# First loads on two queues, and the row table loaded in two parts

**Profiler page.** One profiled execution on the slowest core, in us unless ns is written; L12 is line 12 of the kernel. 1 busy time (PEld: TensorE's weight loads), 2 busy tenths in 40 slices (PEclk: granted clock), 3 DMA queues, 4 the chain that ended last, 5 costly groups with the idle time before them and its releaser, 6 DMA issues.

```text
span 575.1 us, 9352 instructions; the slowest of 8 cores (573.1 to 575.1 us)
## 1 busy us (share of the span) xinstructions
PE 381.1 (66%) x3044; PEld 268.5 (47%) x3044; DVE 414.1 (72%) x970; ACT 275.2 (48%) x743; POOL 243.2 (42%) x213
## 2 busy tenths in 40 slices
PE   0200485257895663878778787879787879796855
PEld 0100451145792431465546464647474647473644
DVE  0799884633214749798989888888989888989842
ACT  0221310024342211657585858485858485858572
POOL 0634311420400217474747473737373737464600
PEclk9999999986797756879897979897989897989887
DMA  6995000000000000000041004000400050000000
GB/s 153 326 329 183 2 1 0 0 1 1 2 0 0 1 0 0 2 1 1 2 137 52 2 2 156 34 2 0 166 24 2 2 186 5 0 2 2 1 2 9
DMA packets 3587, 25.70 MB, mean 45 GB/s; under 512 B 747, under 2 KB 1876, under 8 KB 2388
## 3 DMA queue, kind: packets, MB, share of 16 engines
q1 hardware_dynamic: 3540, 25.11, 13.4%
HBM read 24.98 MB, written 0.13 MB: 44 GB/s over the span
## 4 chain that ended last, share of the span: by engine, by line
DVE 27%; issue 24%; PE 20%; POOL 9%; ACT 1%; DVEq 0%; POOLq 0%; ACTq 0%
DVE arena L1519 5%; DVE arena L1462 3%; DVE arena L1540 3%; DVE ss L1550 3%; PE pC L818 3%; DVE ss L1545 3%; DVE mx L1498 2%; POOL arena L634 2%; POOL arena L640 2%; PE pD L996 2%; PE pC L935 2%; PE pA L964 2%; DVE arena L1509 1%; PE pC L945 1%; PE pB L973 1%
## 5 line engine op out<-in xcount | busy, mean ns | idle before, releaser
L648 POOL TENSOR_TENSOR arena<-arena,RT 128x512 f32<-128x512 f32 x24 | 37.9, 1580 | 58.6 <-issue 53.3
L1026 PE MATMUL pB<-ident_sb,arena 128*128 128x128 f32 x96 | 24.7, 407 | 43.9 <-DVE arena L1533 43.9
L1230 ACT ACTIVATE arena<-pB,nm,rn 128x128 f32<-128x128 f32 x96 | 42.4, 462 | 14.0 <-DVE nm L1502 14.0
L1533 DVE TENSOR_TENSOR arena<-arena,rsum 128x512 f32<-128x512 f32 x48 | 45.9, 956 | 1.6
L165 POOL TENSOR_TENSOR N<-N,minus_half 128x1 f32<-128x1 f32 x14 | 7.7, 549 | 85.4 <-DVE N L158 61.5
L1026 PEld LDWEIGHTS pB<-ident_sb,arena 128*128 128x128 f32 x96 | 15.8, 201 | 57.3 <-DVE arena L1533 57.3
L1230 ACT ACTIVATE arena<-pA,nm,rn 128x128 f32<-128x128 f32 x96 | 42.5, 472 | 0.0
L1462 DVE TENSOR_TENSOR arena<-arena,RT 128x256 f32<-128x256 f32 x48 | 42.4, 922 | 0.0
L1198 ACT COPY arena<-pC 128x512 f32<-128x512 f32 x24 | 14.1, 585 | 48.0 <-PE pC L1103 32.3
L880 PE MATMUL pC<-arena 128*16 128x8 f32 x256 | 7.0, 174 | 43.1 <-DVE arena L1602 43.1
L634 POOL TENSOR_TENSOR arena<-arena 128x512 f32<-128x512 f32 x24 | 30.7, 1279 | 6.7 <-DVE arena L1462 5.9
(11 more groups left out here) (327 smaller groups left out, 1192.0 us busy)
## 6 DMA issues: line engine op xcount, KB each, us to landing
WL<-w_l SPq DMA_DIRECT2D x6, 2624.0 KB, 11.5
arena<-mw SPq DMA_DIRECT2D x2, 2048.0 KB, 17.2
W<-w SPq DMA_DIRECT2D x1, 1540.0 KB
R<-r SPq DMA_DIRECT2D x1, 906.5 KB
RT<-scales SPq DMA_DIRECT2D x1, 768.0 KB
W<-w SPq DMA_DIRECT2D x1, 398.0 KB
B<-l_b SPq DMA_DIRECT2D x1, 384.0 KB
X<-x SPq DMA_DIRECT2D x1, 128.0 KB, 2.6
```

The lines of the kernel that those rows point to most:

```text
L648: pool.tensor_tensor(by_head(rc[:, 0, eight(j)]), by_head(qk[:, 0, eight(j)]), RT[:, unit(n)[1], 0, :].unsqueeze(1).to_broadcast([T, NH // ...
L1026: ins = pe.transpose(group(g)[:, 128 * i:128 * i + 128], prob[:, 4 * g + i, :], ident[:])
L1230: ins = act.activation(prob[:, 4 * g + i, :], group(g)[:, 128 * i:128 * i + 128], ACT.Exp, bias=nm[:, h:h + 1], scale=rn[:, n % 2, 0, h:h ...
L1533: dve.tensor_tensor(prob[:, 4 * g:4 * g + 4, :], prob[:, 4 * g:4 * g + 4, :], rsum[:, in_group(g)].unsqueeze(2).to_broadcast([T, 4, T]), A ...
```

**Timings so far.**

| | before |
|---|---|
| time, median of 3 runs | 577.21 us (577.20 to 577.92) |
| the profiled execution, slowest core | span 575.1 us |
| spans of the 8 cores | 573.1 to 575.1 us |
| busy: PE, DVE, ACT, POOL | 381.1, 414.1, 275.2, 243.2 us |
| bytes moved by transfers | 25.70 MB, of which 14.24 MB in the first 60 us |

**Computes.**

```python
x = x + tanh(g_xattn[0]) * L0_xattn(layernorm(x), ctx, ...)   # the block around the change
x = x + tanh(g_ffn[0])   * L0_moe(layernorm(x), ...)
x = x + tanh(g_xattn[1]) * L1_xattn(layernorm(x), ctx, ...)
x = x + tanh(g_ffn[1])   * L1_six_layers(layernorm(x), ...)

def L0_xattn(x_text, x_vision, ...):
    ...                                           # scores, top 32 of 72+, softmax -> attn_mean
    c_t = attn_mean @ (x_vision @ Wv)
    x = layernorm(x_text) * g_norm_in + b_norm_in
    scale_in, shift_in = split(c_t @ W_film_in + b_film_in)
    x = x * (1 + mod_gate * scale_in) + mod_gate * shift_in
    y = s4d(x, log_dt, A_re, A_im, C_re, C_im, D_skip)
    ...

def s4d(x, log_dt, A_re, A_im, C_re, C_im, D_skip):
    dt = exp(log_dt); dtA = dt[:, None] * A       # A = A_re + i A_im, C likewise
    dC = C * (exp(dtA) - 1) / A
    K = 2 * einsum('dn,dnl->dl', dC, exp(dtA[:, :, None] * arange(L))).real
    ...                                           # convolution with K by an FFT, + x * D_skip
```

**Patch.** The row table is laid out anew, with what the setup needs (277 of 1,813 columns, 138.5 of 906.5 KB) first. SP loads it in two parts; the second has a semaphore of its own, which POOL awaits before stage 2 of the attention and DVE before stage 3. X, the context CX, `ident` and the text mask `tm8` are issued by ACT, ahead of its first wait; on SP the first weights lead. `ld_first` still counts seven transfers.

```diff
-R0_AT, R0_ALL = offsets(("g_in", D), ("b_in", D), ("g_ffn", D), ("b_ffn", D), ("g_out", D), ("b_out", D), ("b2", D), ("film", 4 * D),
-                        ("br", NE), ("bo", D), ("gates", 4), ("mod", 1), ("log_dt", D), ("dskip", D), ("experts", NE))
+R0_AT, R0_ALL = offsets(("gates", 4), ("mod", 1), ("log_dt", D), ("dskip", D), ("experts", NE), ("br", NE),
+                        ("g_in", D), ("b_in", D), ("g_ffn", D), ("b_ffn", D), ("g_out", D), ("b_out", D), ("b2", D), ("film", 4 * D), ("bo", D))
+R0_FIRST = R0_AT["g_in"][0]
@@ sync
-            sp.dma_start(X[:], a["x"].rearrange("b t d -> t b d")).then_inc(s_x, 16)
+            sp.dma_start(W0[:, 0:W0_FIRST], a["w0"][:, 0:W0_FIRST]).then_inc(ld_first, 16)
+            sp.dma_start(R0[:, 0:R0_FIRST], a["r0"][0:R0_FIRST].partition_broadcast(128)).then_inc(ld_first, 16)
             sp.dma_start(CO[:], a["cols"]).then_inc(ld_first, 16)
-            sp.dma_start(R0[:], a["r0"].partition_broadcast(128)).then_inc(ld_first, 16)
-            sp.dma_start(W0[:, 0:W0_FIRST], a["w0"][:, 0:W0_FIRST]).then_inc(ld_first, 16)
-            sp.dma_start(tm8[:], a["tmask"]).then_inc(ld_first, 16)
             sp.dma_start(vm8[:], a["vmask"]).then_inc(ld_first, 16)
-            sp.dma_start(ident[:], a["ident"]).then_inc(ld_first, 16)
-            sp.dma_start(CX[:], a["ctx"].rearrange("p (b s) -> p b s", b=B)).then_inc(ld_first, 16)
+            sp.dma_start(R0[:, R0_FIRST:], a["r0"][R0_FIRST:].partition_broadcast(128)).then_inc(ld_rows, 16)
             sp.dma_start(W0[:, W0_FIRST:], a["w0"][:, W0_FIRST:]).then_inc(ldc, 16)
@@ gpsimd
+            pool.wait_ge(ld_rows, 16)
             pipeline_step(x0, 4, B, 2)
             pipeline_step(x0, 4, B, 3)
@@ scalar
+            act.dma_start(X[:], a["x"].rearrange("b t d -> t b d")).then_inc(s_x, 16)
+            act.dma_start(CX[:], a["ctx"].rearrange("p (b s) -> p b s", b=B)).then_inc(ld_first, 16)
+            act.dma_start(ident[:], a["ident"]).then_inc(ld_first, 16)
+            act.dma_start(tm8[:], a["tmask"]).then_inc(ld_first, 16)
             act.wait_ge(s_zero, 3)
@@ vector
+            dve.wait_ge(ld_rows, 16)
             pipeline_step(x0, 4, B, 3)
```

More of the change, by code:

```diff
@@ L338, in blocks @@
             return p[:].rearrange("p b (c t) -> p (b c) t", t=128)
-        ld_first, ldc = sem("first_constants_loaded"), sem("constants_loaded")
+        ld_first, ld_rows, ldc = sem("first_constants_loaded"), sem("rows_loaded"), sem("constants_loaded")
         s_w = [sem("w_even"), sem("w_odd")]
```

**Outcome.** The edit cost 1.9% of the run time.

The changed kernel took 588.24 us (median of 4 runs, 587.42 to 589.56) against 577.29 us before on the same chip: slower, with a ratio of 1.0186, 95% interval 1.0167 to 1.0204. By this ratio 10.7 us were lost (1.86% of 577.3 us; the two medians lie 10.95 us apart) where 4.2 us of gain had been forecast.

What follows compares the result with a forecast made beforehand. The prediction took the first wait, on seven transfers, as the bound: release falls from 13.73 to 10.6 us with less data, then near 9.5 us with a shorter tail, gaining about 4.2 us; 573.0 us, range 570.9 to 575.6 us.

Steps and rivals of the forecast that it cites:

- The first wait sets the start of a closed chain: Start of kernel: DVE's first work waits until 13.73 us; the chain runs to 100 us, so a shift reaches the end nearly whole.
- 768 KB of the row table leave the awaited set: First wait: awaited data shrinks from about 1,577 to 809 KB, moved by 7.3 us; plus 3.3 us, release at 10.6 us.
- a tail of small last packets and the landing: End of first wait, 10.4 to 13.73 us: almost nothing moves for 3.3 us; a parallel queue cuts 1 to 2 us.
- the sum: First wait's release: 7.3 plus 3.3 us, less 1 to 2 us, gives near 9.5 us, a gain of about 4.2 us.
- The second part lands long before it is read: Row table's second part, first read at 80.13 us: the two new waits cost nothing; ACT's four issues fit its idle time.
- The way to the other side: First transfers: ACT's short packets take turns with SP's long ones; context or mask lands at 15.5 us, about 579 us; slower 0.05.

**Why the prediction was wrong.**

The change made the kernel 10.7 us slower (577.29 to 588.24 us, ratio 1.0186) because it put the context, 97 short packets that all go through one transfer engine, on ACT's queue beside SP's bulk loads, and that engine served the two queues in turn, one packet of each. In the kernel before, these packets started 28 ns apart and were through in 2.7 us. After the change, the last of them started 0.59 us apart on average, with that engine's shares of `ident` and the text mask behind them in the same queue; of 105 gaps between them on the eight cores, 95 were filled from end to end by one long packet of SP's queue. The first work (DVE's, which waits for all seven first transfers) began at 25.62 instead of 13.73 us on the slowest core. With the context alone moved back to SP's queue, ahead of the bulk, the kernel took 576.44 us against 577.04 us before; with the bulk held back until the first set had landed, 575.64 us against 578.55 us. Both leave the second queue in use, so it is not the second queue as such.

Point by point:

- *The first wait sets the start of a closed chain, and its shift reaches the end.* Right. The wait ended 11.9 us later, the chain behind it kept its length (66.46 us to the first use of the table's second part, against 66.40), and over the change and five variants the time followed the first work of the core that begins last, to within 1.1 us.
- *768 KB of the row table leave the awaited set, and the release comes at about 10.6 us.* Right as far as it goes. With this part alone, all on one queue, the first work began at 9.49 to 11.62 us and the time fell by 0.35%, 2.0 us.
- *The 3.3 us from 10.4 us on are a tail of small last packets and the landing, and a queue of their own that starts in parallel shortens it by 1 to 2 us.* This step failed, and with it the sum. The profile before showed a rate of 22 to 27 GB/s from 10.4 to 11.6 us, a tenth or so of the usual, which is one engine working alone and not short packets on all sixteen. And it wasn't true that almost nothing moved until the release at 13.73 us: from 12.0 to 13.6 us the rate was 116 to 373 GB/s, the bulk behind the context, while the context still trailed on its engine. Splitting the context into 96 partitions and 1, in the kernel before, removed the flat stretch and 1.6 us. "In parallel" held only for the issue: both queues run on the same engines. Instead of a shorter tail there was a longer one: the last increment of the semaphore came 14.5 us after the 81st of 84 (25.52 and 11.07 us), where before it came 2.4 us after the 83rd (13.62 and 11.24 us), each on the slowest core.
- *The second part lands long before it is read, so the two new waits cost nothing; ACT's four issues cost nothing.* Right. The second part landed at 14.4 us and was read at 92.08 us; ACT's last issue ended at 3.88 us, 21.7 us before ACT had anything to compute.
- *The way to the other side: short packets take turns with the long ones, the release comes at 15.5 us and the time is 579 us.* The mechanism was the right one, but its price was too low by 9 us and its chance, 0.05 for slower, far too low. Its 15.5 us would have been near the mark only for a context spread over all engines: with the context split in that way the first work of the eight cores began at 13.40 to 17.34 us and the time was 0.60% above before. What was missing is the count of packets on the busiest engine: 97 for the context against 8 for `ident` or the mask.

Of the 10.7 us, about 7.3 us (1.86% less 0.60%) belong to the context's being on one engine and about 3.5 us to short packets taking turns with the bulk although spread. That second share isn't a fixed price of two queues: with the context on SP's queue, on seven of the eight cores the small packets had passed before the large bulk packets came, and nothing of it was left. Whether there it was ACT's earlier issue of the mask (1.74 against 2.76 us) or SP's later issue of the bulk (5.37 against 2.99 us for the larger transfer) was not tried apart. The changed kernel itself gives about the same split: on the eight cores, 81 of the 84 increments of the first wait were in by 11.07 to 17.75 us, so without the engine with the context the last core would have begun near 17.9 us (an estimate: 17.75 us and the 0.1 us that lies between 25.52 and 25.62 us). The records don't name the engine; that the context's packets share one is read from their single file, from the one increment, from the gaps that SP's packets fill, and from the effect of the split.

**What to carry to other kernels.**

Here a second queue started transfers sooner but didn't give them engines of their own: a short transfer that work waits for should be ahead of the bulk in its own queue, or the bulk should be held until the awaited set has landed (here one wait on SP: 14 us faster than the change as made and 3.4 us faster than the kernel before, of the 4.2 us that the change was to gain). Look at the partition count of every awaited transfer: 97 partitions went through one engine, 96 were spread over all, and that alone was worth 0.28% in the untouched kernel. A flat stretch at a tenth or less of the usual rate (here 23 GB/s) is the sign to look for.

**What the runs showed of the hardware that was not expected.**

- One transfer engine served a queue of 616-byte packets at one per 28 ns (22 GB/s) when alone, and at one per 0.59 us while the other queue had packets of 6,144 and 12,320 bytes for it, which it took one at a time in between: a 21-fold slowdown of the short packets, while the core's total rate stayed at 269 GB/s (10.4 to 25.6 us).
- Even the text mask, of 2 bytes per partition, spread over all engines, landed up to 14.5 us after its issue beside the bulk (issued at 2.76, landed at 17.24 us, with the context split).
- The last landings differ between cores by 4 to 5 us under this sharing (20.85 to 25.62 us in the changed kernel, 13.40 to 17.34 us with the context split), against 1.2 us with the bulk held back (10.00 to 11.24 us).
